# A two-stream language-model tower: three wkv products move from GpSimd to VectorE, and a residual addition starts later

### What is the reference?

```python
def _wkv(w, u, k, v):
    def step(carry, kv):
        p, q, o = carry
        kt, vt = kv
        no = jnp.maximum(o, u + kt)
        A = jnp.exp(o - no)
        E = jnp.exp(u + kt - no)
        y = (A * p + E * vt) / (A * q + E)
        no2 = jnp.maximum(w + o, kt)
        A2 = jnp.exp(w + o - no2)
        E2 = jnp.exp(kt - no2)
        return ((A2 * p + E2 * vt, A2 * q + E2, no2), y)
    ...
h = _ln(x, g1, b1)
k = h @ Wk
v = h @ Wv
sr = jax.nn.sigmoid(h @ Wr)
y = _wkv(spatial_decay / Tlen, spatial_first / Tlen, k, v)
x = x + sr * y @ Wo
h2 = _ln(x, g2, b2)
...
h = h + _L1_attn_ref(_layernorm(h, axis=-1), ...)
```

### Which lines change?

VectorE now computes the three products itself, in its own order, and the semaphore steps for them are gone; the gated numerator is computed one step earlier than GpSimd did. GpSimd's residual addition waits until the whole stream is centred, instead of for the means, and stands one step later in its program.

```diff
             ch(dve.tensor_tensor_scan(Q_prev[:, cs], A2[:, cs], E2[:, cs], 0.0, ALU.mult, ALU.add))
             yield
-            dve.wait_ge(told("EV_ready", s), before("EV_ready") + 1)
+            dve.wait_ge(told("vT_ready", s), before("vT_ready") + QS)
+            ch(dve.tensor_tensor(seq(EV)[:, sb, 1:], seq(E2)[:, sb, 1:], seq(vT)[:, sb, 0:P - 1], ALU.mult))
             ch(dve.tensor_tensor_scan(P_prev[:, cs], A2[:, cs], EV[:, cs], 0.0, ALU.mult, ALU.add))
...
             ch(dve.tensor_tensor(num, O_prev[:, cs], num, ALU.mult))
-            dve.wait_ge(told("Ev_ready", s), before("Ev_ready") + 1)
-            dve.tensor_tensor(num, num, vT[:, cs], ALU.add).then_inc(told("num_ready", s), 1)
+            ch(dve.tensor_tensor(vT[:, cs], kT[:, cs], vT[:, cs], ALU.mult))
+            ch(dve.tensor_tensor(num, num, vT[:, cs], ALU.add))
+            dve.wait_ge(told("srT_ready", s), before("srT_ready") + QS)
+            ch(dve.tensor_tensor(num, num, srT[:, cs], ALU.mult))
             yield
             dve.wait_ge(told("den_inverse", s), before("den_inverse") + 1)
             ch(dve.tensor_tensor(den, den, rden, ALU.mult))
             ch(dve.scalar_tensor_tensor(rden, den, -2.0, rden, ALU.add, ALU.mult))
-            dve.wait_ge(told("num_gated", s), before("num_gated") + 1)
...
@@ stream_pool
-            pool.wait_ge(told("E2_ready", s), before("E2_ready") + 1)
-            pool.wait_ge(told("vT_ready", s), before("vT_ready") + QS)
-            pool.tensor_tensor(seq(EV)[:, sb, 1:], seq(E2)[:, sb, 1:], seq(vT)[:, sb, 0:P - 1], ALU.mult)\
-                .then_inc(told("EV_ready", s), 1)
-            yield
-            pool.wait_ge(told("EV_ready", s), before("EV_ready") + 1)
-            pool.wait_ge(told("E_ready", s), before("E_ready") + 1)
-            pool.tensor_tensor(vT[:, cs], kT[:, cs], vT[:, cs], ALU.mult).then_inc(told("Ev_ready", s), 1)
-            yield
-            pool.wait_ge(told("num_ready", s), before("num_ready") + 1)
-            pool.wait_ge(told("srT_ready", s), before("srT_ready") + QS)
-            pool.tensor_tensor(P_prev[:, cs], P_prev[:, cs], srT[:, cs], ALU.mult).then_inc(told("num_gated", s), 1)
...
-            pool.wait_ge(sem(f"mean{s}"), norm_no("ln5"))
+            pool.wait_ge(sem(f"centred{s}"), count_of(NORMS, "ln5", s * QS + QS - 1))
             for q in qs:
                 pool.tensor_tensor(h[:, tq(q), :], h[:, tq(q), :], fn[:, tq(q), :], ALU.add).then_inc(told("x3_added", s), 1)
```

More of the change, by code:

```diff
@@ L1294, in tower @@
                     ("ln4_var", 1), ("x4_ready", QS), ("A2_log", 1), ("E2_log", 1), ("d_ready", 1),
-                    ("den_ready", 1), ("num_ready", 1), ("ysT_ready", QS), ("x5_ready", QS),
+                    ("den_ready", 1), ("ysT_ready", QS), ("x5_ready", QS),
                     ("kk_max_a", QS),
@@ L1305, in tower @@
                     ("route_exp", 1), ("coefT_ready", 1)),
-            "pool": (("h2_ready", QS), ("x3_ready", QS), ("EV_ready", 1),
-                    ("Ev_ready", 1), ("num_gated", 1), ("x3_added", QS), ("kk_pool_a", QS),
+            "pool": (("h2_ready", QS), ("x3_ready", QS), ("x3_added", QS), ("kk_pool_a", QS),
                     ("kk_pool_b", QS)),
@@ L2026, in stream_pool @@
             yield
-            pool.wait_ge(sem(f"mean{s}"), norm_no("ln5"))
+            yield
+            yield
+            yield
+            pool.wait_ge(sem(f"centred{s}"), count_of(NORMS, "ln5", s * QS + QS - 1))
             for q in qs:
                 pool.tensor_tensor(h[:, tq(q), :], h[:, tq(q), :], fn[:, tq(q), :], ALU.add).then_inc(told("x3_added", s), 1)
-            yield
             yield
```

### What did one profiled run look like?

How to read it: one execution, slowest core, us unless ns; L and a number is a source line. 1 busy time by engine, 2 the same in 40 slices (tenths; PEclk the granted TensorE clock), 3 DMA queues, 4 the chain that set the end, 5 groups by cost and what they waited for, 6 DMA issues and landing times.

```text
span 936.2 us, 12168 instructions
## 1 busy us (share of the span) xinstructions
PE 701.5 (75%) x3757; PEld 411.8 (44%) x3757; DVE 750.0 (80%) x1188; ACT 554.5 (59%) x1259; POOL 306.3 (33%) x319
## 2 busy tenths in 40 slices
PE   0223989889999982799999999999276050396998
PEld 0222534444444451566666666766145020243443
DVE  0135899899898888599999999999676899966797
ACT  0034888788888851687887877877232286155200
POOL 7777870000000001234554554554105424330000
PEclk9985999999999995899999999999675575587999
DMA  2232110000000001000000000000000000000000
GB/s 23 22 20 24 17 15 1 1 1 1 1 0 1 0 1 45 1 1 1 0 0 0 0 0 0 0 1 1 1 0 1 0 0 0 0 1 1 1 22 22
DMA packets 18341, 5.37 MB, mean 6 GB/s; under 512 B 16352, under 2 KB 17280, under 8 KB 18304
## 3 DMA queue, kind: packets, MB, share of 16 engines
q0 software_dynamic: 3072, 2.50, 3.1%
q1 hardware_dynamic: 15232, 2.41, 1.4%
HBM read 3.84 MB, written 1.05 MB: 5 GB/s over the span
## 4 chain that ended last, share of the span: by engine, by line
PE 54%; DVE 24%; issue 7%; POOL 7%; ACT 7%; DVEq 0%; DMA 0%; ACTq 0%; POOLq 0%
PE ps L710 9%; PE ps L1542 5%; POOL R L2160 5%; PE ps L702 5%; PE ps L703 5%; PE ps L953 4%; PE ps L974 4%; PE ps L929 3%; PE ps L994 3%; DVE R L640 2%; PE ps L955 2%; PE ps L1402 2%; ACT R L1086 2%; PE ps L1397 2%; PE ps L1019 1%
## 5 line engine op out<-in xcount | busy, mean ns | idle before, releaser
L640 DVE TENSOR_TENSOR R<-R 128x1024 f16<-128x1024 f32 x128 | 156.0, 1225 | 23.5 <-ACT R L600 20.9
L1086 ACT ACTIVATE R<-ps,R 128x128 f32<-128x128 f32 x512 | 146.7, 381 | 13.5 <-PE ps L974 8.6
L710 PE MATMUL ps<-R,F 128*128 128x512 f16 x512 | 131.3, 379 | 4.6 <-DVE R L640 4.5
L600 ACT ACTIVATE R<-ps 128x1024 f32<-128x1024 f32 x128 | 129.9, 1022 | 1.9 <-PE ps L703 1.4
L702 PE MATMUL ps<-R 128*128 128x512 f16 x256 | 97.1, 379 | 5.6 <-ACT R L600 4.7
L703 PE MATMUL ps<-R 128*128 128x512 f16 x256 | 97.0, 379 | 0.0
L1170 DVE COPY R<-ps 128x512 f32<-128x512 f32 x128 | 87.6, 685 | 7.1 <-PE ps L974 6.2
L953 PE MATMUL ps<-KZ,qs 128*128 128x512 f32 x256 | 92.8, 445 | 0.1
L1160 DVE TENSOR_REDUCE R<-ps 128x4 f32<-128x512 f32 x128 | 87.2, 682 | 6.4 <-PE ps L955 5.6
L974 PE MATMUL ps<-ident,R 128*128 128x128 f32 x512 | 77.5, 274 | 7.1 <-DVE R L1170 7.1
L599 ACT ACTIVATE R<-ps 128x1024 f16<-128x1024 f32 x64 | 65.5, 1023 | 25.2 <-PE ps L703 24.7
(11 more groups left out here) (356 smaller groups left out, 1494.7 us busy)
## 6 DMA issues: line engine op xcount, KB each, us to landing
out_dram<-h SPq DMA_DIRECT2D x3, 256.0 KB, 2.3
R<-L_tok_fourier_table_dram,idx POOLq DMA_INDIRECT x32, 3.2
R<-in_L_ffn_wq_dram SPq DMA_DIRECT2D x32, 1.0 KB
R<-n_L_tok_visit_table_dram,idx POOLq DMA_INDIRECT x32, 2.9
R<-in_L_tok_emb_table_dram,idx POOLq DMA_INDIRECT x32, 3.3
F<-in_L_ffn_Wd_dram SPq DMA_DIRECT2D x2, 256.0 KB
R<-in_L_ffn_fc_w_dram SPq DMA_DIRECT2D x16, 1.0 KB
cols<-in_L_ffn_fc_b_dram SPq DMA_DIRECT2D x16, 0.1 KB
```

Source lines behind the costliest of these rows:

```text
L600: act.activation(e32[:, u, :].rearrange("p (b n) -> p b n", b=2), s_in, ACT.Exp, scale=1.0 / FSCALE ** 2, accum_out=racc[:, bass.ds(j, 1), ...
L640: dve.tensor_tensor(el[:, u, :], e32[:, u, :], eh[:, u, :], ALU.subtract).then_inc(sem("e_split"), 1)
L710: pe.matmul(ps[:, ACC[k] + c, :], F4[:, bass.ds(j, 1), C:3 * C].rearrange("p t c -> p (t c)"), part[:, u, c * BANK:(c + 1) * BANK], start= ...
L1086: last = act.activation(Pb[:, e, g * P:(g + 1) * P], ps[:, e, g * P:(g + 1) * P], ACT.Exp, bias=negmax[:, e, g:g + 1])
```

### How fast was the old version?

| | before |
|---|---|
| time, median of 3 runs | 939.87 us |
| the profiled execution's own time | 938.4 us |
| its span in the profile | 936.2 us |
| VectorE busy | 750.0 us (80%), 1188 instructions |
| GpSimd busy | 306.3 us (33%), 319 instructions |
| TensorE busy | 701.5 us (75%) |
| ScalarE busy | 554.5 us (59%) |
| VectorE busy, stretch 760 to 810 us | 9.93, 9.93, 9.86, 9.51 and 9.59 us of each 10 us |
| GpSimd busy, the same stretch | 5.33, 3.77, 6.83, 2.72 and 3.79 us of each 10 us |
| fifth norm's centring (L1327, 128x512, VectorE), at 801.04 us | 2.37 us for two |
| GpSimd's residual addition (L2029), at 801.09 us | 3.45 us for two |

### Faster or slower?

The edit hardly moved the run time (-0.48%).

| | before | after |
|---|---|---|
| time, median (17 runs each) | 939.68 us | 935.41 us |
| ratio, with 95% interval | | 0.9952 [0.9934, 0.9969] |
| the profiled execution's own time | 938.4 us | 935.6 us |
| its span | 936.2 us | 933.9 us |
| VectorE busy | 750.0 us | 745.7 us |

The kernel is faster by 0.48%, about 4.5 us by the ratio. The times of each kernel fall into two groups some 5 us apart (before: 12 of 17 runs at 938.7 to 939.9 us and 5 at 943.3 to 944.3; after: 13 at 933.9 to 936.1 and 4 at 939.5 to 940.5), so a median and a ratio need not move by the same amount. VectorE took on six products of 1.22 us and is nevertheless busy 4.3 us less.

The account below looks back on a forecast made before the run. The prediction took VectorE to set the time from the first wkv scan to the fifth layer norm. 10.0 us given back against 7.5 us added, put at about 2.6 us less, gave 937.1 us, range 933.5 to 940.3 us.

Parts of the forecast that it names:

- VectorE sets the time there: From the first wkv scan to the fifth layer norm VectorE runs almost without a gap, so its cost per operation matters.
- 10.0 us removed, 7.5 us added, net 2.6 us: In the wkv part, VectorE regains 10.0 us from GpSimd's three products per stream and spends 7.5 us computing them.
- The residual's addition takes from the next operations what it took from the centring, so it is worth nothing: At the fifth norm, the later addition meets the next stream's reciprocal refinement or small norm operations; given nothing.
- Behind the fifth norm the gain is carried to the end: After the fifth norm the order of work is unchanged, so the about 2.6 us gain reaches the end.

### Why was the prediction right, and where one step missed?

The prediction was 937.1 us, 0.3% less, in a range of 933.5 to 940.3; the kernel took 935.41 us, 0.48% less. The direction, the mechanism and the sum for the products held; the value of the other part was missed, so the gain of 2.8 us that was forecast came out as 4.3 us. That the time still lies in the range is owed to the width of the range, which reached 3.6 us below the forecast. The chances given were 0.66 for a time within 0.5% and 0.27 for one faster by more; 0.48%, with an interval of 0.31 to 0.66%, lies on the border of the two, so that it fell on the likelier side is partly luck.

**The main cause.** In the kernel before, five of GpSimd's six products on two SBUF tensors kept VectorE's two-input operations waiting, about 2 us each, in a stretch where VectorE has no gap. Moving the products to VectorE costs 1.22 us each and gives these waits back. With the products alone moved, the kernel took 938.87 us, ratio 0.9971, and the stretch from the first scan to the fifth norm became 2.47 us shorter. The other 1.95 us of the 4.45 us that this stretch gained come from the residual's addition, told below. With six products added on GpSimd whose results nothing uses, on other buffers, the changed kernel took 948.47 us and not 935.41. The Trainium skill, "SBUF — State Buffer", section "SBUF: two separate sides", says that where a VectorE instruction with two SBUF inputs meets a GpSimd instruction that reads SBUF, the one that starts first has the ports that they share for its whole length and the other is blocked until then. The traces agree: 1.22 us becomes 3.18 us, not some per cent more, and it is the later one that waits (a scan begun at 762.85 us, behind a GpSimd product begun at 762.69 us, took 4.43 us and not 2.28).

**VectorE sets the time there.** Held. From 760 to 790 us it was busy 29.7 of 30 us before and 29.5 of 30 us after. The reciprocals of the denominator that ScalarE makes were done at 781.26 and 790.78 us, and VectorE read them at 787.23 and 799.98 us.

**10.0 us removed, 7.5 us added, net 2.6 us.** Held: 2.47 us by the traces of the products alone, and 0.29% by the ratio. (10.0 less 7.5 is 2.5; it was put down as 2.6, and 937.1 us is 2.8 us below 939.87.) The reason that the sum could be done from one trace: the same form of product appeared both undisturbed (1.22 us) and disturbed (3.18 us), and each excess stood beside a GpSimd product in time.

**The residual's addition takes from the next operations what it took from the centring, so it is worth nothing.** This step missed. For the first stream it is right: it cost 1.08 us at the centring and 1.08 us at the first refinement product before, and 0.94 us at each of two refinement operations after. For the second stream it is wrong: the prediction put at nothing a part worth 1.95 us in the stretch, because it looked at the new wait and not at the new place. Both streams share one program order on GpSimd. One step later puts the second stream's addition behind the first stream's squares, which wait for TensorE and for VectorE's maxima. So it starts at 822.80 us and not at 813.41 us, where VectorE waits for TensorE or reads PSUM and is not held up, and 1.08 us at the centring and 0.79 us at a small product are saved. With the wait changed but the step put back, the addition did what was forecast: it met the small products of the norm, two of which took 1.18 us and not 0.17, and the stretch was 52.26 us, as with the products alone (52.23) and not as with both (50.25). With only the addition changed, it was 52.75 against 54.70 us before. The two parts add: 2.47 and 1.95 make 4.42, and both together gave 4.45 us.

**Behind the fifth norm the gain is carried to the end.** Only in part in the profiled pair. Of the 4.45 us, 3.38 are left at the addition of the feed-forward part (76.40 us from the first scan before, 73.02 after) and 2.72 at the end. The first 1.07 us of this loss go with TensorE's clock. Windows of 2 us of the kernel before, and then after (busy us and count of PE, PEld, DVE, ACT and POOL; then the granted clock):

```profile
822.00:824.00 2.00, 2.00 (x8) 0.68 (x4) 1.97 (x4) 0.60 (x1) 0.00 (x0) 0.50 0.00 0
824.00:826.00 2.00, 2.00 (x14) 1.16 (x12) 1.01 (x3) 1.30 (x3) 1.52 (x2) 0.95 0.00 0
```
```profile
820.00:822.00 2.00, 2.00 (x9) 1.11 (x6) 0.71 (x2) 1.01 (x2) 1.23 (x2) 0.50 0.00 0
822.00:824.00 2.00, 2.00 (x11) 1.15 (x11) 0.95 (x2) 1.48 (x4) 2.00 (x2) 0.89 0.00 0
```

The granted clock went from 0.50 (1.2 GHz) to full (2.4 GHz) about 2 us earlier than before, while the work came 4 us earlier. So the end of the first projection and the second stream's eight transposes right behind it ran mostly at the low clock, 0.33 and 0.74 us longer; in the timeline of the kernel before, and then after:

```profile
821.22 3.45 PE L1402 MATMUL ps<-R,F 64*128 64x512 f32 x8 [0.95 <-ACT R L1379]
824.60 1.09 PE L1369 MATMUL ps<-ident,xc 128*128 128x128 f32 x8
```
```profile
817.18 3.78 PE L1401 MATMUL ps<-R,F 64*128 64x512 f32 x8 [0.95 <-ACT R L1378]
820.89 1.83 PE L1368 MATMUL ps<-ident,xc 128*128 128x128 f32 x8
```

The other traces fit: the eight transposes took 1.09 us with the products alone moved, 1.72 us with only the addition changed and 1.92 us with the products moved and the addition given its new wait but not its new place, and from the norm's scaling to the addition of the feed-forward part these three were 0.13, 0.95 and 1.15 us longer than before. The further 0.66 us that are lost up to the end have no explanation here.

How much of the gain reaches the end in a typical execution is open. From the first scan to the last instruction the traces give 2.25 us for the products alone, 0.43 us for the addition alone and 2.72 us for both, so that little of the addition's 1.95 us is left. The medians say something else: they fell by 0.8, 0.9 and 4.3 us. One trace of each kernel cannot settle this. That the two parts add is therefore shown for the stretch, not for the time of the whole kernel.

### What carries over to other kernels?

Before work is given to GpSimd to unburden a busy VectorE, compare the prices that the trace shows: here a 128x1024 float32 product on two SBUF tensors costs VectorE 1.22 us if it does it itself and about 2 us of blocking if GpSimd does it beside gapless two-input work. Here such an operation on GpSimd cost nothing where VectorE read PSUM, reduced, or waited for TensorE. When a `yield` or a wait is moved in one of several interleaved streams, write down the engine's new program order across the streams: here it mattered which instructions of the other stream the operation came to stand behind (2.0 us in the stretch), and the new semaphore by itself gained nothing.

### What did the runs show of the hardware?

```profile
783.01 2.29 DVE L1825 TENSOR_TENSOR_SCAN R<-R 128x1024 f32<-128x1024 f32 x1
...
787.39 3.32 POOL L2017 TENSOR_TENSOR R<-R 128x1024 f32<-128x1024 f32 x1
788.54 3.25 DVE L1832 TENSOR_TENSOR R<-R 128x1024 f32<-128x1024 f32 x1
```

So a long row of VectorE operations did not push GpSimd aside; each GpSimd product of 2.35 us beside it cost VectorE 1.96 to 2.17 us.

Size does not protect: a product of 16 numbers a partition, 0.17 us alone, took 1.18 us beside an addition of GpSimd. Not held up were operations that read only one tensor from SBUF, the other from PSUM or none. In the kernel before a GpSimd product runs beside two such:

```profile
797.99 2.35 POOL L2021 TENSOR_TENSOR R<-R 128x1024 f32<-128x1024 f32 x1 [7.28 <-DVE R L1836]
798.86 0.69 DVE L1850 TENSOR_TENSOR fn<-fn,ps 128x512 f32<-128x512 f32 x1 [0.35 <-PE ps L1471]
799.58 1.22 DVE L1853 TENSOR_REDUCE st<-fn 128x16 f32<-128x1024 f32 x1
```

It took 2.35 us, the shortest of the six, and the addition from PSUM and the reduction kept their 0.69 and 1.22 us. This is the one of the six products that cost nothing. Scans were held up as products were (4.43 us and not 2.28), and so were scalar-tensor-tensor operations with two inputs in SBUF (2.17 us and not 1.23).
